# Recommendation model on one core: the attention of a step in one place, products on two banks, five chunks of 2, 3, 4, 4 and 3 tiles

**Profiler page.** The page is one execution under the profiler, slowest core; times in us unless marked ns, Lnnn a source line. Parts: engine busy times, 40 slices in busy tenths (PEclk is TensorE's granted clock), DMA queues, the critical chain, the costliest instruction groups (busy, mean ns, idle before and its releaser), DMA issues. The chain is left out here.

```text
span 2128.8 us, 32802 instructions
## 1 busy us (share of the span) xinstructions
PE 1930.7 (91%) x9608; PEld 1515.8 (71%) x9608; DVE 1333.4 (63%) x2213; ACT 903.5 (42%) x1963; POOL 900.1 (42%) x854
## 2 busy tenths in 40 slices
PE   2666556999999999999999999999999999999997
PEld 1444335777777887777777887777777888888885
DVE  3554554666777766667777755667777654445553
ACT  1443442445445344664445335654445233322223
POOL 7777775566555520556565601556550000000000
PEclk7765657999999999999999999999999999999998
DMA  5111113334333462334334452334333352333330
GB/s 162 49 51 50 50 47 85 99 108 126 118 110 116 125 211 74 101 88 129 119 106 119 145 184 71 102 89 129 119 107 92 107 178 81 90 97 99 95 90 20
DMA packets 99535, 220.31 MB, mean 103 GB/s; under 512 B 21648, under 2 KB 27040, under 8 KB 99232
## 3 DMA queue, kind: packets, MB, share of 16 engines
q1 hardware_dynamic: 62928, 136.90, 21.4%
q0 software_dynamic: 27136, 55.63, 10.4%
q10 hardware_dynamic: 9296, 25.70, 3.2%
HBM read 205.29 MB, written 12.85 MB: 102 GB/s over the span
## 5 line engine op out<-in xcount | busy, mean ns | idle before, releaser
L394 POOL DMA_INDIRECT e<-in_item_table,idx_all x800 | 849.4, 1062 | 656.3 <-issue 310.7
L1090 DVE TENSOR_TENSOR Wl<-raw,Wh 128x640 fp32r<-128x640 f32 (+1 forms) x420 | 338.1, 805 | 294.1 <-DVEq L1089 292.9
L774 ACT ACTIVATE Wh<-raw 128x640 fp32r<-128x640 f32 (+1 forms) x420 | 301.7, 722 | 501.5 <-ACTq L773 492.0
L522 PE MATMUL xps<-X0h,Wh 128*128 128x512 f32 x900 | 365.1, 406 | 6.7 <-PEq L520 6.7
L522 PE MATMUL xps<-X1h,Wh 128*128 128x512 f32 x900 | 359.4, 399 | 0.0
L524 PE MATMUL xps<-X0h,Wl 128*128 128x512 f32 x900 | 352.4, 392 | 0.0
L523 PE MATMUL xps<-X0l,Wh 128*128 128x512 f32 x900 | 352.2, 391 | 0.0
L524 PE MATMUL xps<-X1h,Wl 128*128 128x512 f32 x900 | 351.0, 390 | 0.0
L523 PE MATMUL xps<-X1l,Wh 128*128 128x512 f32 x900 | 350.7, 390 | 0.0
L737 ACT ACTIVATE e<-e,pw 128x128 f32<-128x128 f32 x800 | 242.7, 388 | 15.4 <-ACTq L128 15.4
L522 PEld LDWEIGHTS xps<-X0h,Wh 128*128 128x128 f32 x900 | 169.9, 189 | 40.7 <-issue 8.6
(11 more groups left out here) (144 smaller groups left out, 2212.6 us busy)
## 6 DMA issues: line engine op xcount, KB each, us to landing
raw<-in_cross_K SPq DMA_DIRECT2D x360, 320.0 KB, 2.9
raw<-in_w SPq DMA_DIRECT2D x60, 256.0 KB, 2.6
e<-in_item_table,idx_all POOLq DMA_INDIRECT x800
dnn_scratch<-dn ACTq DMA_DIRECT2D x12, 960.0 KB
x1f<-dnn_scratch ACTq DMA_DIRECT2D x3, 2048.0 KB, 9.8
x1f<-dnn_scratch ACTq DMA_DIRECT2D x3, 1792.0 KB, 15.5
dn<-in_embT SPq DMA_DIRECT2D x1, 1024.0 KB, 5.4
img_scratch<-dn ACTq DMA_DIRECT2D x1, 1024.0 KB, 4.6
```

The source lines that it names most:

```text
L394: nc.gpsimd.indirect_dma_start(out=dst, out_offset=None, in_=table, in_offset=bass.IndirectOffsetOnAxis(ap=idx_all[:, t, s:s + 1], axis=0) ...
L522: m0 = mm(out, wh, Xh[:, 0:T, k, :], start=(k == 0), stop=False)
L774: af(Wh[:, split_slot(w), 0:n], raw[:, rs, 0:n], ACT.Copy).then_inc(hi_done, 1)
L1090: v.tensor_tensor(Wl[:, rs, 0:n], raw[:, rs, 0:n], Wh[:, slot, 0:n].bitcast(F32), ALU.subtract).then_inc(lo_done, 1)
```

**Starting point.**

- time, median of 3 runs: 2133.14 us (2130.62 to 2135.54)
- profiled execution, its own time: 2130.66 us
- its span: 2128.8 us
- TensorE busy: 1930.7 us (91%), mean granted clock 0.938
- VectorE busy: 1333.4 us (63%)
- ScalarE busy: 903.5 us (42%)
- GpSimd busy: 900.1 us (42%)

**Task.**

```python
target = item_table[item_id] + gelu(_ln(item_emb_d128 @ mm_w + mm_b, mm_ln_g, mm_ln_b))
seq_emb = item_table[item_seq]                       # (2048, 50, 128)
x = concat([t, seq_emb, t - seq_emb, t * seq_emb])   # t = target, broadcast over the 50
scores = relu(x @ aw1 + ab1) @ aw2 + ab2             # masked where item_seq == 0
hist_feat = einsum('bs,bsd->bd', softmax(scores), seq_emb)
sparse = stack([like_feat, view_feat, item_id_feat, item_img_feat, hist_feat])
w = sigmoid(relu(mean(sparse) @ se_w1 + se_b1) @ se_w2 + se_b2)
se = sparse * w
bil = [(se[:, i] @ bil_W[i]) * se[:, j] for i < j]   # 10 of them
dnn_in = concat([se, bil])                           # (2048, 15 * 128)
xc = dnn_in
for i in range(2):
    xc = dnn_in * (xc @ cross_K[i] + cross_bias[i]) + xc
h = gelu(_ln(xc @ w1 + b1, ln1g, ln1b))              # 512 wide
h = gelu(_ln(h @ w2 + b2, ln2g, ln2b))               # 256 wide
return sigmoid(h @ w3 + b3)
```

**Modification.** The chunks are of 2, 3, 4, 4 and 3 tiles, so the opening holds two tiles and the weights are streamed five times. In a step all three weight blocks come first on TensorE, and then the attention: score of one group, hidden layer of the next, ten transposes (five and five before) of the one after, with one copy of 1280 columns on ScalarE. Products alternate between two PSUM banks; the bank set free, and one more, hold the ten transposes. VectorE closes the output of the step before at the start of a step, ahead of the weight splits. The gathers of tiles 0 to 4 (0 to 3 before) are waited for in tens, of the later ones in fives, and a tile's three feature gathers come at its last group for tiles from 2 on.

```diff
@@ -16,13 +16,14 @@
 HID = 64
 FIELDS = 5
 FEATS = FIELDS + FIELDS * (FIELDS - 1) // 2
-TILES = (4, 4, 4, 4)
+TILES = (2, 3, 4, 4, 3)
 CHUNKS = len(TILES)
 BASE = tuple(sum(TILES[:c]) for c in range(CHUNKS))
 TPC = max(TILES)
 NB = TPC * P
 GRP = 10
 SUB = 5
+AHEAD = TILES[0] + TILES[1]
 NG = SEQ // GRP
 KG = 5
 UNITS = FEATS // KG
@@ -32,7 +33,9 @@
 WRING = 6
 LOOK = RING - 1
 SBUFS = 3
-BANKS = 3
+BANKS = 2
+FCB = BANKS
+SPOTS = (0, 1, 3, FCB)
 EPS = 1e-5
 LEAST = -3.0e38
...
+
+
+def plan_opening(plan, lead):
+    for t in range(TILES[0]):
+        s = lead + NG * t
+        last = s + NG - 1
+        for g in range(NG):
+            k = s + g
+            plan[k].grp = plan[k + 1].open = plan[k + 2].summed = (t, g)
+
+            plan[k + 3 if (t, g) == (TILES[0] - 1, NG - 2) else k + 2].sums.append((t, g))
+        plan[max(s - 5, 0)].fetch = plan[s - 3].aim = plan[s - 2].swing = plan[s - 1].share = plan[s].neg = t
+        plan[last + 2].fold = plan[last + 2].gate = plan[last + 3].lift = plan[last + 4].pair = t
+
+
+def plan_steps(plan, start):
+    where = {}
+    t = TILES[0]
+    for c in range(1, CHUNKS):
+        for ks in GROUP_STEPS[TILES[c]]:
+            where[t] = [start + STEPS * (c - 1) + k for k in ks]
+            t += 1
+    for t, ks in where.items():
+        s, last = ks[0], ks[-1]
+        for g, k in enumerate(ks):
+            plan[k].grp = plan[k + 1].copied = plan[k + 1].open = (t, g)
+            plan[k + 2].maxed = plan[k + 2].scored = plan[k + 3].summed = (t, g)
+        plan[s - 5].fetch = plan[s - 2].aim = plan[s - 1].swing = plan[s].swung = plan[s].share = plan[s + 1].neg = t
+        plan[last + 3].fold = plan[last + 4].gate = t
+    for t, ks in where.items():
+        k = ks[-1] + 4
+        while plan[k].grp:
+            k += 1
+        b = k + 1
+        while plan[b].share is not None:
+            b += 1
+        assert plan[k].lift is None and plan[b].bil is None and (b - start) % STEPS < STEPS - 1
+        plan[k].lift = plan[k + 1].lifted = plan[b].bil = plan[b + 1].pair = t
+
+        if t + SBUFS in where:
+            assert where[t + SBUFS][0] - 5 >= k + 1
 
 
 def make_plan():
...
-        gate = last + 2 if t < TILES[0] else last + 3
-        plan[last + 2].fold = plan[gate].gate = plan[gate + 1].lift = plan[gate + 2].pair = t
-        if t >= SBUFS:
-            assert fetch > where[t - SBUFS][-1] + (5 if where[t - SBUFS][-1] >= open_steps else 4)
...
         img_d = nc.dram_tensor("img_scratch", (ntiles, P, EMB), F32, kind="Internal").ap()
 
 
-        xps = ps("xps", [P, BANKS + 1, 512])
-        FCB = BANKS
...
@@ -406,16 +431,16 @@
             features(0)
             for t in range(ntiles):
                 for g in range(NG):
-                    if g == 2 and t + 1 < ntiles:
+                    if g == (2 if t < TILES[0] else NG - 1) and t + 1 < ntiles:
                         features(t + 1)
                     if t:
                         pool.wait_ge(e_free, 1).then_inc(e_free, -1)
                     for s in range(g * GRP, (g + 1) * GRP):
                         gather(e[:, s, :], table_d, t, s, e_landed[g])
-                        if t >= TILES[0] and (s + 1) % SUB == 0:
+                        if t >= AHEAD and (s + 1) % SUB == 0:
 
                             pool.wait_ge(e_landed[g], (t * GRP + s + 1 - g * GRP) * DMA)
-                    if t < TILES[0] and g:
+                    if t < AHEAD and g:
 
                         pool.wait_ge(e_landed[g - 1], (t + 1) * (DMA * GRP))
 
...
@@ -453,27 +478,29 @@
                 pe.wait_ge(tp_free, 1).then_inc(tp_free, -1)
                 nc.tensor.transpose(gps, tgt[:], ident[:]).then_inc(tp_ready, 1)
 
-            def hidden(shared=True):
+            def hidden(scored):
 
                 pe.wait_ge(te_ready, 1).then_inc(te_ready, -1)
-                for a, b in ((0, 512), (512, SUB * P)):
-                    if a and shared:
-
-                        pe.wait_ge(hscore_free, 1).then_inc(hscore_free, -1)
+                for a, b in ((512, SUB * P), (0, 512)):
                     for u in range(2):
                         last = mm(hsum[u * HID:(u + 1) * HID, a:b], A12[:], eT[:, u, a:b], start=True, stop=False)
-                    if b == SUB * P:
+                    if b == 512:
                         last.then_inc(eT_free, 2)
                     for u in range(2):
                         last = mm(hsum[u * HID:(u + 1) * HID, a:b], A3[:], teT[:, u, a:b], start=False, stop=True)
+                    if scored and b == SUB * P:
+
+                        last.then_inc(score_ready, 1)
                 last.then_inc(h_ready, 1)
 
-            def score(to=hscore):
-
+            def score(to, opened):
+
+                pe.wait_ge(hscore_free, 1).then_inc(hscore_free, -1)
                 pe.wait_ge(hid_ready, 1).then_inc(hid_ready, -1)
                 for s in range(SUB):
                     last = mm(to[:, 2 * s:2 * s + 2], hidT[:, s * P:(s + 1) * P], col("aw2h", 0, 2), start=True, stop=True)
-                last.then_inc(score_ready, 1)
+                if not opened:
+                    last.then_inc(score_ready, 1)
 
             def head_share(t):
                 par = t % 2
@@ -489,11 +516,17 @@
                     last = nc.tensor.transpose(tps2[:, f * P:(f + 1) * P], S[:, t % SBUFS, f, :], ident[:])
                 last.then_inc(tp2_ready, 1)
 
-            def tail_turn(t):
-                pe.wait_ge(se_ready, 1).then_inc(se_ready, -1)
+            def turns(lift, swing):
+                if lift is not None:
+                    pe.wait_ge(se_ready, 1).then_inc(se_ready, -1)
+                if swing is not None:
+                    pe.wait_ge(tgt_ready, 1).then_inc(tgt_ready, -1)
                 pe.wait_ge(tp_free, 1).then_inc(tp_free, -1)
-                for f in range(FIELDS):
-                    last = nc.tensor.transpose(tps[:, f * P:(f + 1) * P], S[:, t % SBUFS, f, :], ident[:])
+                if lift is not None:
+                    for f in range(FIELDS):
+                        last = nc.tensor.transpose(tps[:, f * P:(f + 1) * P], S[:, lift % SBUFS, f, :], ident[:])
+                if swing is not None:
+                    last = nc.tensor.transpose(gps, tgt[:], ident[:])
                 last.then_inc(tp_ready, 1)
 
             def tail_bilinear():
...
@@ -628,34 +659,32 @@
                 products(p.chunk, p.layer, p.n, 0)
                 if T and 2 <= k < T + 2:
                     fc_turn1(k - 2)
-                if p.open:
-                    hidden()
-                if p.pair is not None:
-                    tail_bilinear()
-                if p.grp:
-                    transposes(*p.grp, 0)
-
+                if T and k == T + 4:
+                    fc_turn2(pairs(T)[0])
+                if T > 2 and k == T + 5:
+                    fc_turn2(pairs(T)[1])
+                if T and k == T + 6:
+                    fc_w3(T)
                 products(p.chunk, p.layer, p.n, 1)
-                if p.grp:
-                    transposes(*p.grp, 1)
-                elif p.swing is not None:
-                    head_turn()
-                if T and k == T + 3:
-                    fc_turn2(pairs(T)[0])
-                if T > 2 and k == T + 4:
-                    fc_turn2(pairs(T)[1])
-                if T and k == T + 5:
-                    fc_w3(T)
-
                 products(p.chunk, p.layer, p.n, 2)
+
                 if T and 2 <= k < T + 2:
                     fc_w2(k - 2)
+                if p.scored:
+                    score(hscore, p.open is not None)
+                elif p.open:
+
+                    pe.wait_ge(hscore_free, 1)
+                if p.open:
+                    hidden(p.scored is not None)
+                if p.grp:
+                    transposes(*p.grp, True)
+                elif p.lift is not None or p.swing is not None:
+                    turns(p.lift, p.swing)
                 if p.share is not None:
                     head_share(p.share)
-                if p.open:
-                    score()
-                if p.lift is not None:
-                    tail_turn(p.lift)
+                if p.bil is not None:
+                    tail_bilinear()
...
@@ -724,6 +753,18 @@
                 act.sem_inc(tp_free, 1)
                 act.sem_inc(tT_ready, 1)
 
+            def copy_turns(lift, swing):
+                act.wait_ge(tp_ready, 1).then_inc(tp_ready, -1)
+                if swing is not None:
+                    done(af(tT[:, swing % 2, :], gps, ACT.Copy))
+                    act.sem_inc(tT_ready, 1)
+                if lift is not None:
+                    act.wait_ge(dnn_stored, DMA * (lift - TILES[0]))
+                    done(af(dn[:, 0:FIELDS, :].rearrange("p s b -> p (s b)"), tps, ACT.Copy))
+                    act.sem_inc(S_free, 1)
+                    act.sem_inc(seT_ready, 1)
+                act.sem_inc(tp_free, 1)
+
             def exps(g):
```

(155 more changed lines are left out.)

9 lines of the change are left out of this document (2 added, 7 removed).

**Estimate beforehand.** Gathers were taken to pace the opening and TensorE the time from there. The terms -138 + 57 + 22 + 35 - 20 - 6 gave -50 us, so 2083 us, range 2035 to 2125 us.

**After the run.** Run time went up by 15.0%.

The changed kernel takes 2453.26 us in the median (2444.9 to 2455.15), the kernel before 2132.88 us in runs beside it. The ratio is 1.1498, with a 95% interval of 1.1484 to 1.1512. The prediction was 2083 us.

What follows compares the result with a forecast made beforehand.

Steps and rivals of the forecast that it cites:

- One place of attention per step saves switches and late transposes, -20 us.: In steps with attention: one place of attention per step saves switches and late transposes, -20 us.
- Their attention comes back inside chunks, 28.6 us per tile.: Attention of the two tiles taken from the opening returns inside chunks, 2 x 28.6 = +57 us.
- the prediction's terms for them: For the new chunks: opening -138, attention +57, weights +22, waits +35, last chunk of three tiles -6 us.
- VectorE nearly catch up in the short chunk: Chunk of two tiles: VectorE about 245 us against about 265 on TensorE; waits in both directions +25 us.
- -138 us for two tiles fewer in the opening: Opening, before the first product: paced by gathers, 68.8 us a tile, so two tiles fewer remove 138 us.
- +22 us for the fifth stream of weights: A fifth chunk streams all weights again; chunks of 2, 3, 3 for two of 4: 162 + 481 - 621.
- The strongest way to slower: TensorE waits 1.4 us for VectorE in each of 70 attention steps: +98 us, 2181 us; slower had chance 0.10.

**Why the prediction was wrong.**

**The main cause of the measured outcome.** The rearranged step loses 176 us by itself: put on the old chunks of four tiles it made 2309 us of 2133. The prediction had written it down as a gain of 20 us. With the new chunks it costs 231 us (2453 against 2222 us with the old step and the same chunks), and 114 us of these come from one order on ScalarE: at the start of each step it waits for VectorE to close the output of the step before, ahead of the copy of the transposes and of the weight split for which VectorE itself waits next. With the copy and the split put ahead of that wait, and nothing else changed, the time fell from 2453 to 2339 us (one run). The rows of a single step show the ring: transposes done at about 1241.2 us, ScalarE held until 1250.6, VectorE held 2.15 us for ScalarE's split, TensorE held 2.35 us at the hidden layer. With that order put right, the last two waits are gone from the same step, and it takes 16.4 us in place of 20.5. The Trainium skill, on the page TensorE: Matmul & The Clock Gate, section "Architectural detail: the array is 16× 32×32, not 1× 128×128", says that the queues of ScalarE and VectorE are strictly first in, first out; the trace agrees, with a ScalarE that waits 9.32 us in front of a copy whose data is there.

**"One place of attention per step saves switches and late transposes, -20 us."** This step failed. Its mechanism exists: a step with a whole group and nothing else took 14.8 us in a chunk of four tiles, against 14.9 to 15.9 before. But it was priced on TensorE alone, where the diff also reordered ScalarE and VectorE. Most of the loss sits in the two steps per tile in which VectorE folds and gates it, the third and fourth behind the step with its last group of transposes. All steps of the four chunks with attention, each from its first product to that of the next, in one execution of each kernel:

| us | changed kernel | ScalarE's order put right | old step, same chunks |
|---|---|---|---|
| the 28 third and fourth steps | 555 | 518 | 392 |
| the other 92 steps | 1218 | 1164 | 1165 |

So ScalarE's order was all that the other steps had lost, and 37 of the 163 us in these 28. Some of them begin the next tile too: in the third chunk steps of 16 to 23 us where 14.8 would do, and 26.1 us for the step that gates the chunk's last tile. In this last one the transposes stand in the gate's own step, and the timeline of the kernel after shows TensorE held for 11.15 us until VectorE, a step behind, has applied the gate (L1093):

```profile
1548.89 0.47 PE L555 MATMUL xps<-X1h,Wh 128*128 128x512 f32 x1 [1.65 <-PEq L549]
...
1553.48 0.75 DVE L1143 SCALAR_TENSOR_TENSOR x0f<-xps,cols,x0f 128x512 f32<-128x512 f32 x1 [0.26 <-DVEq L1142]
...
1556.27 0.63 ACT L828 ACTIVATE X0h<-x0f 128x512 fp32r<-128x512 f32 x1 [13.64 <-ACTq L826]
...
1562.46 0.83 DVE L1093 TENSOR_TENSOR S<-S,tiny 128x640 f32<-128x640 f32 x1
...
1563.73 1.30 PE L527 MATMUL xps<-ident,S 128*128 128x128 f32 x5 [11.15 <-PEq L524]
```

**"Their attention comes back inside chunks, 28.6 us per tile."** This price was read in chunks of four tiles and carried to chunks of two and three. A chunk's length less its plain products (1350 products of 0.12, 0.173 or 0.227 us: 162, 234 and 306 us) gives this, per tile of attention in the chunk:

| us per tile | 2 tiles | 3 tiles | 4 tiles | 4 tiles |
|---|---|---|---|---|
| old step, new chunks | 54 | 40 | 30 | 35 |
| changed kernel | 72 | 56 | 44 | 49 |

With the old step kept, the new chunks alone took 2222 us, 4.3% more than before, where the prediction's terms for them came to -30 us. The prediction saw VectorE nearly catch up in the short chunk and gave 25 us for it. In fact VectorE sets the pace there: with 29.5 us of its work left out (part of the history's sum) the chunk of two tiles fell by 23.4 us. Busy time hid it, 222 of 325 us, because VectorE also waits for its own results and for ScalarE. In the chunk of three tiles that relief gave nothing: TensorE's wait for landed gathers rose from 10.3 to 24.5 us. Gathers waited for in tens, with VectorE's work as it was, gave 9.7 us there. So both hold that chunk; relief of both at once was not tried.

**"-138 us for two tiles fewer in the opening"** was right: 144.5 us measured. **"+22 us for the fifth stream of weights"** was about right: with the 0.12, 0.173 and 0.227 us from start to start the term is 162 + 467 - 613 = +16 us. Switching weights was not the limit. The five `w1` stages took 25.6 us more than the four before; for that the prediction had no term.

**The clock.** In the chunks before, TensorE's clock was granted in full (1.00, which is 2.4 GHz). In the four chunks with attention after the change it is 0.85, 0.89, 0.94 and 0.95 in the mean, from stretches at 1.2 GHz that follow TensorE's waits. Deficit times length is 57 + 50 + 29 + 23 = 159 us, which bounds what it lost by that, since pauses lie in it too. The Trainium skill, page TensorE: Matmul & The Clock Gate, section "Terms", takes the loss as the time throttled times the part of the clock that is missing, which is this same sum. By the same sum the old step with these chunks has 45 us (0.91, 0.97, 1.00 and 0.99), and the changed kernel with ScalarE's order put right 112 us (0.87, 0.92, 0.96 and 0.97). The prediction had no term for it: a wait is paid again in slower products behind it. Right behind the 2.35 us wait told above the granted clock was 0.5, and the hidden layer took 4.0 us up to the transposes that follow, against 2.3 us at 1.00 in the same step with ScalarE's order put right.

**The strongest way to slower** that the prediction named, TensorE waiting 1.4 us for VectorE in each of the 70 attention steps, was the right mechanism and too small: TensorE's idle time in the four chunks is 264 us, 3.8 us for each of these steps (112 us with the old step and the same chunks), and the slower clock comes on top. It is not spread evenly: 174 us of it lie in the 28 steps that fold and gate a tile, 6.2 us in each, and 90 us in the other 92.

**What stays open.** Of the 231 us that the step costs with these chunks, 114 are shown (ScalarE's order). The rest, 117 us by the medians, lies in the 28 steps that fold and gate a tile, which with that order put right still take 126 us more than with the old step. The four among them that gate a chunk's last tile make 56 of the 126: they take 23.5 to 24.9 us, where the old step, which has the transposes of the gated features one step behind the gate, takes 8.8 to 10.7. Moving these transposes one step later in two of the four took 5.5 and 5.8 us off that step and 12 off the whole; moving the fold of ten tiles gave 11. Both are single runs near the scatter of 0.4%. Spreading VectorE's dependent operations gave 24 us, though 126 us of pauses went. Moving the product with the target to the front cost 82 us. Two banks for the products explain little of it: TensorE waits for such a bank only ahead of a step's first product, and all its waits there come to 19 us (14 with the old step's three banks). The hidden layer's place behind the third block was not tried apart.

**What to carry to other kernels.**

When a diff reorders several engines, price each engine's order, not only the one that sets the time: look in every in-order queue for a wait on an engine that itself needs what stands behind that wait. A price per piece of hidden work holds only for the shape it was read in; with less work to hide behind, the next engine's busy time plus its pauses is the bound, and its busy share alone looks harmless. On TensorE read the granted clock of a stretch beside the idle time: a wait can be paid again in slower products behind it.

**What the hardware showed that was not expected.**

Removing pauses between dependent operations from the engine that seemed to pace the step, 126 us of them, gave 24 us: the engine waited longer for others instead. With the old step and the new chunks, gathers waited for in fives took 92 to 96 us a tile in the second chunk, and in tens 80 and 81 us there, against 69 to 73 in the opening (from a tile's first gather to the next tile's).
